# Second attention of a vision tower: score and maximum products issued as one block, running counts in five matmuls, pieces reordered

### What does this kernel compute?

```python
# h: 64 images x 196 tokens x 128 values
x = _layernorm(h)
q = (x @ Wq.T).reshape(b, t, 8, 16)
k = (x @ Wk.T).reshape(b, t, 8, 16)
v = (x @ Wv.T).reshape(b, t, 8, 16)
q = _layernorm(q, q_gamma, q_beta)
k = _layernorm(k, k_gamma, k_beta)
scores = jnp.einsum('bqhs,bkhs->bhqk', q, k) * scale
scores = jnp.where(cols > rows, -jnp.inf, scores)
attn = jax.nn.softmax(scores, axis=-1)
out = jnp.einsum('bhqk,bkhs->bqhs', attn, v).reshape(b, t, e)
h = h + out @ Wo.T + bo
# experts
x = _layernorm(h)
logits = x @ Wg + bg
w, idx = jax.lax.top_k(logits, 2)      # two of eight experts
w = jax.nn.softmax(w, axis=-1)
# every expert: silu(x @ W1 + b1) @ W2 + b2, weighted by w, summed, added to h
```

### Which lines change?

On TensorE, a pair of scores and a pair of approximate scores of a later unit are now issued together, in the order: score products, maximum products, auxiliary products of the scores, masks of the approximate scores. The running counts of `prefix` are formed in five matmuls instead of fourteen, and the order of the other pieces in the turn is new. ScalarE's and VectorE's pieces are put in an order that fits. On VectorE the two comparisons of the logits move from the end of a turn behind the first maxima of the next turn; the normalised rows, the copies of the transposed maxima, the division by the sums and the maxima move within the turn; no arithmetic of VectorE is added or dropped.

TensorE and ScalarE:

```diff
@@ -1487,10 +1487,7 @@
                     lo, size = at[-1]
                     return t[(*at[:-1], slice(2 * lo + 1, 2 * (lo + size), 2))]
 
-                def max_pair(i, skew):
-                    if not on[skew]:
-                        return
-                    u = n - skew
+                def max_products(i, u):
                     if i == 0:
                         done(pe, qT_ready, 1, u)
                         done(pe, kT_ready, 1, u)
@@ -1512,6 +1509,8 @@
                             pe.matmul(p_max[p][:, c:c + size], high(q_high, rows, s4, v, (q0, TILE)),
                                       high(k_high, rows, s4, (k0, size)), start=(c == 0), stop=False,
                                       skip_group_check=True)
+
+                def max_masks(i):
                     for p in range(2):
                         m = places(i + p)[0]
                         if m is None:
@@ -1524,10 +1523,7 @@
                                       mask_qk[:].unsqueeze(1).to_broadcast([TILE, 2, TILE]),
                                       start=False, stop=True, skip_group_check=True).then_inc(maxmm, 1)
 
-                def score_pair(i, skew):
-                    if not on[skew]:
-                        return
-                    u = n - skew
+                def score_products(i, u):
                     if i == 0:
                         done(pe, aux_ready, 1, u)
                         done(pe, exped, 12, u - 1)
@@ -1547,6 +1543,8 @@
                                 pe.matmul(p_sc[p][:, 0:2 * PAIR], kT[rows, s4, o:o + TILE],
                                           q_var[rows, s4, var:var + 2, o:o + PAIR], start=True, stop=False,
                                           skip_group_check=True)
+
+                def score_maxima(i, u):
                     for p in range(2):
                         m, _, _, first = places(i + p)
                         for par in range(2):
@@ -1560,6 +1558,16 @@
                                                  aux_r[:, u % 2, m, 0:PAIR], start=False, stop=True,
                                                  skip_group_check=True)
                         last.then_inc(scored, 1)
+
+                def scores_and_max(i, skew, j, later):
+                    if on[skew]:
+                        score_products(i, n - skew)
+                    if on[later]:
+                        max_products(j, n - later)
+                    if on[skew]:
+                        score_maxima(i, n - skew)
+                    if on[later]:
+                        max_masks(j)
 
                 def qkv_tile(t):
                     if not on[2]:
@@ -1709,43 +1717,36 @@
                         done(pe, kT_ready, 1, u + 4)
                     if not on[3]:
                         done(pe, slotted, N["slotted"], u - 1, 2)
-                    for t in range(TPU):
-                        c = slice(64 + t * EXPERTS, 64 + (t + 1) * EXPERTS)
-                        pe.matmul(p_q[1][0:TILE, c], tri[:], oh_b[:, t, :], start=True, stop=(t == 0))
-                        for b in range(t):
-                            pe.matmul(p_q[1][0:TILE, c], ones_b[:], oh_b[:, b, :], start=False, stop=(b == t - 1))
-                    for t in range(TPU):
-                        last = pe.matmul(p_q[1][0:TILE, 96:96 + EXPERTS], ones_b[:], oh_b[:, t, :],
-                                         start=(t == 0), stop=(t == TPU - 1))
+                    end = 64 + (TPU + 1) * EXPERTS
+                    pe.matmul(p_q[1][0:TILE, 64:64 + TPU * EXPERTS], tri[:], oh_b[:].rearrange("p t e -> p (t e)"),
+                              start=True, stop=False, skip_group_check=True)
+                    for b in range(TPU):
+                        last = pe.matmul(p_q[1][0:TILE, 64 + (b + 1) * EXPERTS:end].rearrange("p (t e) -> p t e", e=EXPERTS),
+                                         ones_b[:], oh_b[:, b:b + 1, :].to_broadcast([TILE, TPU - b, EXPERTS]),
+                                         start=False, stop=(b == TPU - 1), skip_group_check=True)
                     last.then_inc(prefixed, 1)
 
-                score_pair(6, 5)
+                scores_and_max(6, 5, 8, 4)
                 turn_xn()
-                max_pair(10, 4)
                 wo()
                 turn_q_and_k()
-                turn_m()
-                score_pair(8, 5)
+                scores_and_max(8, 5, 10, 4)
                 weigh(0)
                 qkv_tile(0)
                 qkv_tile(1)
-                max_pair(0, 3)
-                score_pair(10, 5)
+                turn_m()
+                scores_and_max(10, 5, 0, 3)
                 qkv_tile(2)
                 qkv_tile(3)
-                max_pair(2, 3)
                 turn_o(0)
+                scores_and_max(0, 4, 2, 3)
                 turn_xn4()
                 prefix()
-                score_pair(0, 4)
-                max_pair(4, 3)
                 weigh(1)
-                score_pair(2, 4)
-                max_pair(6, 3)
+                scores_and_max(2, 4, 4, 3)
                 turn_o(1)
                 gate()
-                score_pair(4, 4)
-                max_pair(8, 3)
+                scores_and_max(4, 4, 6, 3)
                 turn_o_n()
...
-                exps(6, 7, 5)
+                exps(6, 8, 5)
                 if on[2]:
                     u = n - 2
                     done(act, xn_turned, 1, u)
                     done(act, qkv, 4, u - 2)
                     act.copy(xnT[:, u % 2, :], p_tr[:, 0:COLS]).then_inc(xnT_ready, 1)
-                exps(7, 8, 5)
                 if on[3]:
                     u = n - 3
                     done(act, q_turned, 1, u)
@@ -1820,16 +1820,12 @@
                 exps(8, 10, 5)
                 tile(0)
                 tile(1)
-                exps(10, 11, 5)
                 copy_oT(0)
+                exps(10, 12, 5)
                 tile(2)
                 tile(3)
-                exps(11, 12, 5)
                 if on[6]:
                     u = n - 6
-                    done(act, xn4_turned, 1, u)
-                    done(act, gated, 1, u - 2)
-                    act.copy(xn4T[:, u % 2, :], p_q[0][:, 0:COLS]).then_inc(xn4T_ready, 1)
                     done(act, ln4, N["ln4"], u)
                     scatter_done(act, u - ROWS)
                     act.copy(row[:, u % ROWS, 1, :, 0:D], row[:, u % ROWS, 0, :, 0:D]).then_inc(row2_ready, 1)
@@ -1837,8 +1833,14 @@
                     done(act, top, N["top2"], n - 7)
                     act.activation(e2[:], gap[:], ACT.Exp).then_inc(e2_ready, 1)
                 exps(0, 2, 4)
+                if on[6]:
+                    u = n - 6
+                    done(act, xn4_turned, 1, u)
+                    done(act, gated, 1, u - 2)
+                    act.copy(xn4T[:, u % 2, :], p_q[0][:, 0:COLS]).then_inc(xn4T_ready, 1)
                 copy_oT(1)
-                exps(2, 6, 4)
+                exps(2, 4, 4)
+                exps(4, 6, 4)
```

More of the change, by code:

```diff
@@ L1904, in emit @@
                 t_st = Steps(dve, top, N["top2"], n - 7)
-                t_st.k = 3
+                t_st.k = 1
                 h_st = Steps(dve, ln4, N["ln4"], n - 6)
+                s_st = Steps(dve, slotted, N["slotted"], n - 7)
                 root = iter(())
[L1909 to L1977, removed]
@@ L1996, in divide @@
                                       ).then_inc(o_normed, 1)
-                sums(0)
+                maxes(8, 10, 4)
+                if on[7]:
+                    other = lgs[:].unsqueeze(2).to_broadcast([TILE, TPU, EXPERTS, EXPERTS])
+                    own = lgs[:].unsqueeze(3).to_broadcast([TILE, TPU, EXPERTS, EXPERTS])
+                    dve.wait_ge(top, t_st.base + 1)
+                    t_st.mark(dve.tensor_tensor(cmp1[:], other, own, ALU.is_gt))
+                    t_st.mark(dve.tensor_tensor(cmp2[:], other, own, ALU.is_equal))
@@ new lines, in emit @@
+                if on[6]:
+                    u = n - 6
+                    done(dve, wo_done, 1, u)
+                    done(dve, h3o_ready, 1, u)
+                    dma_done(dve, h4_stored, u - 2, u % 2)
+                    h_st.mark(dve.tensor_tensor(h4[:, u % 2].rearrange("p t d -> p (t d)"), p_av[0:TILE, :],
+                                                h3o[:, u % 2].rearrange("p t d -> p (t d)"), ALU.add))
+                if on[7]:
+                    dve.wait_ge(top, t_st.base + 3)
+                    t_st.mark(dve.tensor_tensor(cmp2[:], cmp2[:], lower_e[:], ALU.mult))
+                    t_st.mark(dve.tensor_reduce(best[:, 0, :], lgs[:], X, ALU.max))
+                    dve.wait_ge(top, t_st.base + 4)
+                    t_st.mark(dve.tensor_tensor(cmp1[:], cmp1[:], cmp2[:], ALU.add))
@@ new lines, in emit @@
+                if on[6]:
+                    u = n - 6
+                    done(dve, ln4, N["ln4"], u, 1)
+                    for t in range(TPU):
+                        h_st.mark(dve.bn_stats(stats4[:, t, :], h4[:, u % 2, t, :]))
```

(106 more changed lines are left out.)

2 lines of the change are left out of this document (1 added, 1 removed).

### What did one profiled run look like?

The page is one execution under the profiler, slowest core; times in us unless marked ns, Lnnn a source line. Parts: engine busy times, 40 slices in busy tenths (PEclk is TensorE's granted clock), DMA queues, the critical chain, the costliest instruction groups (busy, mean ns, idle before and its releaser), DMA issues. The chain is left out here.

```text
span 2121.8 us, 45135 instructions
## 1 busy us (share of the span) xinstructions
PE 1750.3 (82%) x13349; PEld 1249.9 (59%) x13350; DVE 1287.1 (61%) x4881; ACT 1053.1 (50%) x2435; POOL 1134.3 (53%) x1035
## 2 busy tenths in 40 slices
PE   4888889884215878289999999999998499999996
PEld 2555555553213655146666666666665489898985
DVE  2788888884654100279999999999987322222222
ACT  2555555651002544156566566566563255555553
POOL 2334444432103887324556556556556477777876
PEclk8999999995556998589999999999998699999998
DMA  9888887841001433301111111111111477676775
GB/s 202 189 199 193 193 205 193 191 115 32 0 23 48 76 63 50 73 29 40 45 47 48 45 47 47 46 46 47 42 39 42 104 130 132 128 137 121 136 132 81
DMA packets 271695, 199.10 MB, mean 94 GB/s; under 512 B 26121, under 2 KB 251947, under 8 KB 271531
## 3 DMA queue, kind: packets, MB, share of 16 engines
q1 hardware_dynamic: 221547, 161.65, 30.4%
q0 software_dynamic: 49984, 35.38, 12.4%
HBM read 144.12 MB, written 52.80 MB: 93 GB/s over the span
## 5 line engine op out<-in xcount | busy, mean ns | idle before, releaser
L2227 POOL DMA_INDIRECT out_dram<-r_yw,r_idx x212 | 328.3, 1549 | 119.7 <-issue 62.2
L2099 POOL DMA_INDIRECT rows_scratch<-routed_row,slot_u x256 | 250.9, 980 | 188.1 <-DVE slot_u L2043 124.8
L1772 ACT ACTIVATE a_probsT<-a_p_sc 98x392 f32<-98x392 f32 x384 | 179.0, 504 | 167.3 <-PE a_p_sc L1556 92.3
L2295 ACT ACTIVATE r_hT<-r_p_up,r_b1T 128x256 f32<-128x256 f32 x424 | 192.6, 474 | 112.6 <-PE r_p_up L2269 107.9
L2256 PEld LDWEIGHTS r_p_y<-w_all,r_hT 128*128 128x128 f32 x1696 | 223.3, 192 | 11.0
L2256 PE MATMUL r_p_y<-w_all,r_hT 128*128 x1696 | 224.0, 275 | 0.0
L2269 PE MATMUL r_p_up<-r_xgT,r_w1e 128*128 128x256 f32 x848 | 221.4, 384 | 0.6 <-ACT r_xgT L2300 0.6
L413 PE MATMUL p_embed<-pix,w_pix 96*128 96x392 f32 x512 | 209.8, 517 | 4.8 <-ACT pix L539 4.8
L656 POOL TENSOR_SCALAR vare<-mv 98x4 f32<-98x4 f32 x64 | 30.4, 476 | 282.6 <-DVE mv L634 207.0
L2312 DVE TENSOR_TENSOR r_yb<-r_p_y,b_all 128x256 f32<-128x256 f32 x106 | 45.0, 425 | 190.6 <-PE r_p_y L2256 185.7
L1868 DVE TENSOR_REDUCE a_negmax<-a_p_max 98x2 bf16<-98x392 f32 x256 | 132.3, 558 | 41.1 <-PE a_p_max L1522 41.1
(11 more groups left out here) (357 smaller groups left out, 4108.3 us busy)
## 6 DMA issues: line engine op xcount, KB each, us to landing
img<-in_x_dram SPq DMA_DIRECT2D x192, 196.0 KB, 4.4
img<-in_x_dram SPq DMA_DIRECT2D x192, 189.0 KB, 4.5
r_w1e<-in_L_ffn_W_dram SPq DMA_DIRECT2D x106, 256.0 KB, 2.8
r_xg<-rows_scratch SPq DMA_DIRECT2D x106, 130.0 KB
xn_scratch<-xn SPq DMA_DIRECT2D x32, 196.0 KB
h_scratch<-h SPq DMA_DIRECT2D x32, 196.0 KB
h<-h_scratch SPq DMA_DIRECT2D x32, 196.0 KB
h3b<-h_scratch SPq DMA_DIRECT2D x32, 196.0 KB
```

Source lines behind the costliest of these rows:

```text
L1772: act.activation(probsT[:, u % 2, i, :], p_sc[i % 2][:, 0:2 * PAIR], ACT.Exp).then_inc(exped, 1)
L2099: pool.indirect_dma_start(rows_dram, bass.IndirectOffsetOnAxis(ap=slot_u[:, u % ROWS, c, t:t + 1], axis=0), row[:, u % ROWS, c, t, :], Non ...
L2227: pool.indirect_dma_start(acc_dram, bass.IndirectOffsetOnAxis(ap=idx[:, (k - 3) % 4, t:t + 1], axis=0), yw[:, (k - 3) % 4, t, :], None, co ...
L2295: act.activation(hT[:, (k - 1) % 2, f, :], p_up[f][:, 0:G], ACT.Silu, bias=b1T[:, bass.ds(e * FC + f, 1)]).then_inc(act_h, 1)
```

### How long did it take before?

| | before |
|---|---|
| time, median of three runs | 2119.76 us (2119.34 to 2122.07) |
| profiled execution: its own time, its span | 2123.47 us, 2121.8 us |
| full pipeline of the second attention, 1200 to 1400 us: TensorE busy, VectorE busy, ScalarE busy, GpSimd busy | 195.06, 184.31, 125.11, 117.84 us of 200 |
| granted TensorE clock in that stretch, as a share of full speed | 1.00 |
| 1100 to 1500 us: first comparison of logits on VectorE (line 2063), mean of one | 2408 ns |
| the same stretch: second comparison, of the same shape (line 2064), mean of one | 434 ns |
| the same stretch: TensorE's wait at line 1512 for the maxima of VectorE | 9.5 us in 18 waits |

### What did the forecast say?

TensorE was taken to set the 22.2 us turn, VectorE close behind at 20.5; savings of 1.2 to 1.8 us less 0.4 leave about 21.1, 35 us less over 32 units: 2085 us, range 2060 to 2113.

### What happened to the run time?

Run time went down by 2.7%.

The changed kernel takes 2061.56 us (median of eight runs, 2059.61 to 2067.55) against 2119.79 us for the kernel before (eight runs): ratio 0.9729, 95% interval 0.9718 to 0.9739, so it is 58.2 us faster.

What follows compares the result with a forecast made beforehand.

Steps and rivals of the forecast that it cites:

- VectorE turns in 20.5 us: Second-attention pipeline: VectorE, busy 184 of 200 us, needs 20.5 us a turn, loses no work and then limits as much.
- the standstill of the comparison: VectorE's first logits comparison, 2.41 against 0.43 us for its twin, may be a stall that goes; not counted on.
- The wait of 0.5 us a turn for the maxima: TensorE's only regular wait, for VectorE's maxima, should shrink because the maxima now come ahead of the comparisons.
- sum of 1.2 to 1.8 us: Fewer row-height switches, fewer count matmuls and a shorter wait together, so TensorE could turn in 20.4 to 21.0 us.
- A switch from 128- to 64-row products: TensorE's auxiliary products: 0.08 us a switch, twelve to six a unit saves 0.5 us; opposite direction 0 to 0.5 us.
- Fourteen count matmuls: TensorE's counts last 0.69 us in fourteen matmuls; five leave about 0.25 us, saving 0.4 us.
- 0.4 us a turn are given back: TensorE and VectorE, near each other and handing over two banks in turn, wait for one another: 0.4 us lost.
- Strongest way to slower: Late maxima hold maximum products and ScalarE's exponentials: four of six joints wait 0.6 us, 0.8 us added per unit, 2145 us.

### Why was the prediction right in direction and too small in size?

The forecast was 2085 us with a range of 2060 to 2113 us; 2061.56 us were measured, inside the range by 1.6 us, which is owed to its width and not to its sum. The direction was right, and the stated limits too: TensorE first, VectorE close behind. The gain is 58 us instead of 35 us. Its main cause is that VectorE's first comparison of the logits no longer stands still for 2 us a turn beside a product on GpSimd: moving it, alone, in the kernel before made that kernel 18.8 us faster, the whole new order with it 23.8 us, and with the comparison put back and everything else as in the changed kernel the time was 2105 us at best, 44 us over the changed kernel. The other 34 us are TensorE's own shorter turn, most of which could come out only in the room so made: on top of the new order the joint blocks (scores and maximum products issued together) made 27.3 us, and the five counts then 6.6 us, the latter not clear of noise. These steps add up to 57.7 us (each taken against the kernel before on its own chip).

Point by point:

- *VectorE turns in 20.5 us, loses no work, and so limits as much as TensorE afterwards; the standstill of the comparison is not counted on.* This is the step that failed. The 20.5 us (20.9 us by the measured full turn of 22.71 us) held the standstill of 2 us: with the new order alone, blocks not joint and fourteen counts, VectorE was busy for 178 of 200 us, against 184 before, which is 19.4 us of a turn of 21.79 us, although its instructions are the same. With that room TensorE could use more of its savings. And without it there would have been no such gain: the changed kernel with the comparison put back to the end of the turn ran 2105 us at best, VectorE busy for 195 of 200 us. About 18 us of that loss are a second standstill: in ten turns a normalised row took 2.15 us instead of 0.33 us beside other work of GpSimd. What was set aside as an uncertain extra was the condition for the rest.
- *The wait of 0.5 us a turn for the maxima should shrink.* It did, and what took it away, the move of the comparisons, was worth 18.8 us by itself, 0.69 us of a full turn. The forecast had the reason right, that the maxima now come ahead of the comparisons, but gave the term no size; its sum of 1.2 to 1.8 us comes out only if 0.3 to 0.4 us stand for it, about half of what it was.
- *A switch from 128- to 64-row products costs 0.08 us, six fewer save 0.5 us, the opposite direction 0 to 0.5 us.* The mechanism was right, the size too small and the condition too narrow. A pair of blocks lasts 1.55 us when joint and 1.82 us when not: 0.10 us less on the score products (the direction that could not be read before), 0.10 us on the auxiliary products, 0.04 and 0.03 us on the maximum products and the masks. Over six pairs that is 1.6 us a turn instead of 0.5 to 1.0 us. And it is not row height alone: a switch from masks over 98 rows and 98 columns to products over 98 rows and 32 columns costs 0.1 us as well (0.30 us for two masks instead of 0.20 us). The Trainium skill says in "TensorEngine Tiling (Array Packing)", section "Key Properties", that changing the tiling mode, and not just the tile, drains TensorE; the traces agree, with 0.1 us lost in each direction.
- *Fourteen count matmuls in 0.69 us become five in about 0.25 us.* They took 0.28 us. Where TensorE was the only limit (new order, blocks not joint) this gave 14.0 us, which is 0.45 us a turn. In the changed kernel 6.6 us were measured, at the edge of the noise, and a full turn is as long with fourteen counts (20.83 us) as with five (20.84 us): what they save there, TensorE waits for VectorE's maxima.
- *0.4 us a turn are given back, because two near engines that hand over two banks wait for each other.* They were about twice that. TensorE's timeline in the changed kernel shows 0.35 us in front of the maximum products that follow the second block of scores (1.09 us to their start instead of 0.74 us), 0.2 us in front of the transposes of the attention output, which wait for VectorE's division, and 0.33 us in front of the transposes of the queries and keys, which wait for GpSimd's product: 0.9 us a turn. The joint blocks could save 1.6 us a turn and brought 27.3 us, or 0.9 us in each of the 31 turns.
- *Strongest way to slower: maximum products, ahead of the auxiliary products, wait for late maxima at four of six joints, 0.6 us each.* Such waits came, at one joint in the timeline, and for 0.35 us. With the comparison put back to the end of the turn they came in number (17.4 us between 1100 and 1500 us instead of 3.4 us), and the kernel lost at least 44 us of the gain.

What stays open is which of the other moved pieces make the remaining 5 us of the new order; what sets the changed kernel's full turn of 20.84 us, for which a loop of waits between TensorE and VectorE is argued from the timelines and not shown; and the exact price of the comparison's old place in the changed kernel, since the runs of that kernel spread over 35 us together with the granted clock, and only the shortest was traced.

### What carries over to other kernels?

An instruction that takes five times as long as its twin of the same shape can be a wait that the profile books as busy time: look at what runs beside it on other engines before such an engine's busy share is taken for a floor. When two engines are within a few per cent of each other, savings on one count only as far as the other has room, so price each saving against the next limit and not by itself: a shorter piece on an engine that waits behind it saves nothing. On TensorE, put products over the same rows and columns of the array side by side: here a change from 64 to 128 rows or back cost about 0.1 us, as much as one of the mask products.

### What did the runs show of the hardware?

- A VectorE instruction with both operands in SBUF stood still until a GpSimd product of 98x1024 elements had ended: in three kernels (before; after; after with the comparisons put back) it ended 0.28 to 0.30 us after that product, whether it had begun 1.5 us behind its start or, by the records, 0.2 to 0.3 us ahead of it. Away from the product it took 0.42 us with the same operands (kernel before with the comparisons moved). With one operand in PSUM the same comparison took its usual 0.42 us beside the product, and reductions that read PSUM ran beside it in 0.52 us each as always. The product took 1.94 to 1.95 us in all these cases.
- The Trainium skill says in "SBUF — State Buffer", section "🔬 SBUF: two separate sides", that VectorE and GpSimd share one pair of ports, which the one that starts first holds for its whole instruction, and that a VectorE instruction with two SBUF inputs falls under this only against a GpSimd operation that reads SBUF. The runs agree on the condition; on "first" they don't bear it out, for the comparison's record begins 0.17 us before the product's (0.29 us with the comparisons put back) and it still ended only after the product. (The records of GpSimd are rough, so this may be a matter of how starts are recorded.)
- GpSimd's indirect transfers did not have this effect on the comparisons: in the kernel after, a two-operand instruction of the same shape ran in 0.42 us beside one of them. An instruction with a single tensor operand is not safe from GpSimd, though: with the comparisons put back, a normalised row (98x128, read from SBUF and written to it) took 2.15 us instead of 0.33 us in ten turns, beside a transfer and the product of 98x512 right behind it, and ended 0.1 us after that product. Beside a transfer alone such a row took up to 0.52 us in the kernel after and then ended 0.02 us after the transfer.
- A switch of TensorE to other rows or columns of the array cost about 0.1 us: 0.84 us instead of 0.74 us for score products over 64 rows in front of products over 128, 0.47 us instead of 0.37 us for those in front of products over 64, and 0.30 us instead of 0.20 us for two masks over 98 columns in front of products over 32 columns.
